# Graph attention with one flat table and masked differences in 16 bits, in a four-block graph network

**Trace summary.** One profiled execution on the slowest core, in us unless ns is written; L12 is line 12 of the kernel. 1 busy time (PEld: TensorE's weight loads), 2 busy tenths in 40 slices (PEclk: granted clock), 3 DMA queues, 4 the chain that ended last, 5 costly groups with the idle time before them and its releaser, 6 DMA issues.

```text
span 1039.1 us, 12880 instructions
## 1 busy us (share of the span) xinstructions
PE 954.8 (92%) x4849; PEld 548.8 (53%) x4849; DVE 604.8 (58%) x1052; ACT 389.9 (38%) x578; POOL 10.4 (1%) x40
## 2 busy tenths in 40 slices
PE   4778999999999999999999998774899999958998
PEld 3556566556655655665566565442344444424565
DVE  6994532262235875443544458877577777776522
ACT  7441511231131114344244334420776677614200
POOL 3000000000000000000000000000000000000000
PEclk9899999999999999999999999987899999988999
DMA  5230032112212230322223110012000000006011
GB/s 195 40 58 16 1 106 51 38 73 50 51 22 82 51 62 1 102 51 42 81 41 51 23 40 1 1 31 82 3 0 1 1 0 1 1 0 112 1 51 51
DMA packets 80038, 43.25 MB, mean 42 GB/s; under 512 B 74720, under 2 KB 74720, under 8 KB 78048
## 3 DMA queue, kind: packets, MB, share of 16 engines
q1 hardware_dynamic: 79968, 42.28, 16.2%
HBM read 21.30 MB, written 2.62 MB: 23 GB/s over the span
## 4 chain that ended last, share of the span: by engine, by line
PE 77%; DVE 18%; ACT 3%; issue 1%; DMA 1%; SPq 0%; DVEq 0%
PE rst L1218 31%; PE agg L1123 29%; PE agg L1266 14%; DVE AH L730 3%; DVE WV L937 2%; DVE HN L727 2%; DVE WV L861 1%; DVE tds L868 1%; PE rst L1290 1%; PE agg L1095 1%; DVE WV L638 1%; DVE HN L680 1%; DVE X L653 1%; DVE HN L850 1%; DVE stat L656 1%
## 5 line engine op out<-in xcount | busy, mean ns | idle before, releaser
L1123 PE MATMUL agg<-AT,HN 125*128 125x417 bf16 (+1 forms) x1680 | 302.3, 341 | 14.5 <-DVE HN L680 13.4
L1123 PEld LDWEIGHTS agg<-AT,HN 125*128 125x128 f16 (+1 forms) x1680 | 163.4, 98 | 149.9 <-DVE HN L680 13.6
L1218 PE MATMUL rst<-WV,HT 128*125 128x512 f16 x840 | 194.1, 381 | 0.0
L1218 PE MATMUL rst<-WV,HN 128*125 128x512 f16 x840 | 192.7, 379 | 0.0
L1266 PE MATMUL agg<-WV,HN 125*65 125x512 f32 (+1 forms) x480 | 176.0, 517 | 6.2 <-DVE WV L937 6.2
L937 DVE SCALAR_TENSOR_TENSOR WV<-WV,fac,AT 125x1250 f32<-125x1250 f32 x80 | 121.0, 1521 | 57.4 <-PE agg L1266 47.9
L1218 PEld LDWEIGHTS rst<-WV,HN 128*125 128x125 f16 x840 | 114.7, 136 | 66.6
L1218 PEld LDWEIGHTS rst<-WV,HT 128*125 128x125 f16 x840 | 115.0, 138 | 65.5 <-issue 1.2
L519 ACT ACTIVATE WV<-HN,fac 125x1250 f32<-125x1250 f32 x80 | 113.9, 1429 | 51.6 <-DVE WV L937 51.6
L1266 PEld LDWEIGHTS agg<-WV,HN 125*65 125x65 f32 x480 | 64.1, 138 | 109.0 <-issue 94.8
L638 DVE SCALAR_TENSOR_TENSOR WV<-rst,unscale,BB 125x512 f32<-125x512 f32 x70 | 52.6, 751 | 115.8 <-PE rst L1218 115.5
(11 more groups left out here) (161 smaller groups left out, 593.1 us busy)
## 6 DMA issues: line engine op xcount, KB each, us to landing
RW<-weights SPq DMA_DIRECT2D x15, 1024.0 KB, 6.8
X<-x SPq DMA_DIRECT2D x5, 512.0 KB, 7.0
out<-X SPq DMA_DIRECT2D x10, 256.0 KB, 2.0
BB<-biases SPq DMA_DIRECT2D x8, 256.0 KB, 3.6
HT<-HN SPq DMA_TRANSPOSE x70, 3.1
HN<-attn SPq DMA_DIRECT2D x2, 256.0 KB, 3.4
WV<-edges SPq DMA_DIRECT2D x1, 313.0 KB, 3.0
abias<-attn_b SPq DMA_DIRECT2D x1, 4.0 KB, 3.5
```

The source lines that it names most:

```text
L1123: ins = nc.tensor.matmul(agg[:, 0, 512 * i:512 * i + hi - lo], HP[0:P, k, w, bass.ds(128 * f, 128)], counts[0:P, k, lo:hi], start=(start a ...
L1218: ins = nc.tensor.matmul(out_ap, sides[s][:, w, k, (128 if s == 0 else P) * m:(128 if s == 0 else P) * m + P], weights16[s][:, v, k, :], s ...
```

**Starting point.**

| what | value |
|---|---|
| time, median of 3 runs | 1041.28 us |
| profiled execution: its own time | 1040.96 us |
| profiled execution: span | 1039.1 us |
| TensorE busy | 954.8 us (92%) |
| VectorE busy | 604.8 us (58%) |
| ScalarE busy | 389.9 us (38%) |
| chain that ended last | PE 77%, DVE 18%, ACT 3% |

**Task.**

```python
# attention block, h = relu(layernorm(x)), 8 heads of 64
for i in range(8):
    Wx = h @ Ws[i] + Wb[i]
    s = Wx[dst] @ a_w[i, :64] + Wx[src] @ a_w[i, 64:] + a_b[i]
    s = leaky_relu(s, 0.2)
    alpha = segment_softmax(s, dst)              # exp(s - max) / sum
    outs.append(segment_sum(alpha[:, None] * Wx[src], dst))
x = x + stack(outs, axis=1).reshape(n, 512)
```

**Change tried.** The factored exponent is split: with `c` = 1 where the score of an edge is at least zero, the weight is `(flat) + c * (steep - flat)` up to a factor of the target. Instead of an f32 matrix of weights for each head, the kernel makes a bf16 matrix of masked counts, which is now the stationary operand. The moving operand is a table in f16, a high and a low part, of two variants of the projected features (64 and a column of denominators each, so 130 columns). The sum over all edges of the flat variant is formed once for all heads from the plain counts (`base_of`, 260 columns a product). The target then lies on the partitions, so there is no copy and no turning of a head's sums. Eight of ten masks are made by ScalarE (`relu(row * BIG-scaled)`) and VectorE (`min` with the counts, in bf16), two (`BY_VECTOR`) by VectorE in one step. Score rows go over a DRAM tensor by DMA and are loaded to all partitions.

Also moved: the scores are computed by TensorE from folded weights (made in layer 2's tile loop, which is unrolled for it); in the tile loop of stage 6 the normalisation goes to ScalarE and eight of the ten low parts to GpSimd; after the last head, sums, statistics and features go by PSUM bank, in four steps; the weights of stage 8 are loaded after the last head's sums, no longer after the projection; stationary operands of the layers have 128 columns, not 125; `WIDE` is 12, not 40.

```diff
-WIDE = 40.0
+WIDE = 12.0
+BIG = 2.0 ** 40
+BY_VECTOR = (4, 9)
+ALL_BANKS = [(0, 3, 3), (3, 1, 1)]
+BY_BANK = [(0, 1, 3), (1, 1, 3), (2, 1, 3), (3, 1, 1)]
...
# GpSimd, stage 6
+            for m in range(T - 2):
+                pool.wait_ge(s_hi, T * 6 + m + 1)
+                nc.gpsimd.tensor_tensor(HP[0:P, m, 1, :], Vb[0:P, m % 2, :], HP[0:P, m, 0, :], ALU.subtract).then_inc(s_hp, 1)
...
# ScalarE
+            def load_rows(h):
+                if h >= 2:
+                    act.wait_ge(s_r, masks_by_scalar(T * (h - 1)))
+                    act.wait_ge(s_cm, T * (h - 1))
+                nc.scalar.dma_start(rows[:, h % 2, :], td_dram[h:h + 1, :].broadcast_to([128, N])).then_inc(s_rows[h % 2], 16)
+
+            def excess(h, k):
+                if k in BY_VECTOR:
+                    return
+                act.wait_ge(s_rows[h % 2], 16 * (h // 2 + 1))
+                if h >= 2:
+                    act.wait_ge(s_unit, T * (h - 1))
+                nc.scalar.activation(mask(h, k)[0:P, 0:N], rows[0:P, h % 2, :], ACT.Relu, bias=fac[0:P, 4, k, h:h + 1]).then_inc(s_r, 1)
...
# VectorE
+            def masked_counts(j):
+                h, k = divmod(j, T)
+                c = mask(h, k)[0:P, 0:N]
+                if k in BY_VECTOR:
...
+                    nc.vector.scalar_tensor_tensor(out=c, in0=rows[0:P, h % 2, :], scalar=fac[0:P, 0, k, h:h + 1], in1=AT[0:P, k, :],
+                                                   op0=ALU.is_ge, op1=ALU.mult).then_inc(s_cm, 1)
+                    return
+                dve.wait_ge(s_r, masks_by_scalar(j + 1))
+                nc.vector.tensor_tensor(c, c, AT[0:P, k, :], ALU.min).then_inc(s_cm, 1)
+
+            def add_head(h, group, fl):
...
+                dve.wait_ge(s_unit, T * h + b)
+                fl(nc.vector.tensor_tensor(sh, of(WX[0:P, a:b, h, :]), sums[:, :, :, 1, :], ALU.subtract))
+                fl(nc.vector.tensor_tensor(SH[0:P, a:b, :], SH[0:P, a:b, :], fac[0:P, 3, a:b, h].unsqueeze(2).broadcast_to([P, b - a, 65]),
+                                           ALU.mult))
+                fl(nc.vector.tensor_tensor(sh, sh, sums[:, :, :, 0, :], ALU.add))
+                fl(nc.vector.tensor_scalar(den[0:P, a:b], SH[0:P, a:b, DH], 1e-30, kinv[0:P, h:h + 1], ALU.max, ALU.mult))
+                fl(nc.vector.reciprocal(den[0:P, a:b], den[0:P, a:b]))
+                fl(nc.vector.tensor_tensor(SH[0:P, a:b, 0:DH], SH[0:P, a:b, 0:DH], den[0:P, a:b].unsqueeze(2).broadcast_to([P, b - a, DH]),
+                                           ALU.mult))
+                to = X[0:P, a:b, DH * h:DH * h + DH]
+                nc.vector.tensor_tensor(to, to, SH[0:P, a:b, 0:DH], ALU.add).then_inc(s_post, b - a)
...
+            def edge_weights_masked():
...
+                for t in range(T):
+                    if t + 1 < T:
+                        weighted(T + t + 1)
+                    dve.wait_ge(s_pr, T + t + 1)
+                    table_low(T + t)
+                    masked_counts(2 * t)
+                    masked_counts(2 * t + 1)
+                    dve.wait_ge(s_bt, t + 1)
+                    nc.vector.tensor_copy(WX[0:P, t, :, :].rearrange("p (b h) n -> p b (h n)", b=2), base_of(t)[0:P]).then_inc(s_be, 1)
...
+                for h in range(HEADS - 1):
+                    for group in ALL_BANKS:
+                        add_head(h, group, fl)
+                    if h + 2 < HEADS:
+                        for k in range(T):
+                            masked_counts(T * (h + 2) + k)
+                normalise_sums(lambda group: add_head(HEADS - 1, group, fl))
...
# TensorE
             def attend():
...
+                pe.wait_ge(s_tab, T)
+                pe.wait_ge(s_fac, 1)
+                for t in range(T):
+                    if t >= 4:
+                        pe.wait_ge(s_be, t - 3)
+                    for k in range(T):
+                        for half in range(2):
+                            for w in range(2):
+                                ins = nc.tensor.matmul(base_of(t)[:, half].rearrange("p (h n) -> p h n", n=65),
+                                                       ATf[0:P, N * k + P * t:N * k + P * t + 128],
+                                                       table(k)[0:P, w, 4 * half:4 * half + 4, 1, :],
+                                                       start=(k == 0 and w == 0), stop=(k == T - 1 and w == 1))
+                    ins.then_inc(s_bt, 1)
+                pe.wait_ge(s_be, T)
                 for h in range(HEADS):
...
+                    if h >= 2:
+                        pe.wait_ge(s_post, T * (h - 1))
+                    for t in range(T):
+                        for k in range(T):
+                            if t == 0:
+                                if h == 0:
+                                    pe.wait_ge(s_tab, T + k + 1)
+                                pe.wait_ge(s_cm, T * h + k + 1)
+                            for w in range(2):
+                                ins = nc.tensor.matmul(ps[:, 4 * (h % 2) + t // 3, 130 * (t % 3):130 * (t % 3) + 130],
+                                                       mask(h, k)[0:P, P * t:P * t + 128],
+                                                       table(k)[0:P, w, h].rearrange("p s n -> p (s n)"),
+                                                       start=(k == 0 and w == 0), stop=(k == T - 1 and w == 1))
+                        ins.then_inc(s_unit, 1)
```

More of the change, by code:

```diff
@@ L39 @@
 SLOPE = 0.2
-WIDE = 40.0
+WIDE = 12.0
+BIG = 2.0 ** 40
+DEN = 2.0 ** 14
+SLOT = 1256
+BY_VECTOR = (4, 9)
+TABLE = 1040
+RAW = 2080
 RATIO_MAX = 50.0
@@ L78, in first, with masks_by_scalar @@
     return T * sum(table[:e])
+def masks_by_scalar(j):
+    return sum(i % T not in BY_VECTOR for i in range(j))
 def averaging(e):
@@ L161, in gnn_kernel @@
         den = sb("den", [128, T], F32)
+        gatc = sb("gatc", [128, 64], F32)
+        shift_c, sigma, kinv, longest, offset2, halved = (gatc[:, a:b] for a, b in ((0, 16), (16, 24), (24, 32), (32, 40), (40, 48), (48, 56)))
+        genf = gatc[:, 56:57]
         WV = sb("WV", [128, 6 * N], F32)
@@ L267, in gnn_kernel @@
         s_one = sem("ones_beside_projections")
+        s_att = sem("attention_vectors_loaded")
+        s_wg = sem("projection_weights_preloaded")
+        s_wac = sem("folded_weights_ready")
+        s_sqg = sem("projection_weights_squared")
+        s_cnp = sem("column_norms_in_psum")
+        s_cnr = sem("column_norms_read")
+        s_sps = sem("scores_in_psum")
+        s_td = sem("target_scores_scaled")
+        s_tdp = sem("target_score_rows_in_psum")
+        s_tdc = sem("target_score_rows_ready")
+        s_tdw = sem("target_score_rows_in_memory")
+        s_rows = [sem("target_score_rows_of_even_heads_loaded"), sem("target_score_rows_of_odd_heads_loaded")]
+        s_pr = sem("weighted_projection_ready")
+        s_ph = sem("table_high_parts_ready")
+        s_tab = sem("table_parts_ready")
+        s_dent = sem("denominator_columns_ready")
+        s_bt = sem("flat_sums_ready")
+        s_be = sem("flat_sums_stored")
+        s_cm = sem("masked_counts_ready")
+        s_unit = sem("masked_sums_ready")
+        s_post = sem("masked_sums_read")
         s_sc = sem("scores_ready")
@@ L333, in _ @@
                     sp.wait_ge(s_hp, T * e)
[L334 to L338, removed]
+                if e != GAT_E:
+                    sp.dma_start(BB[:, :], biases[e - 1:e, :].broadcast_to([128, D])).then_inc(s_b, 16)
+                else:
+                    sp.wait_ge(s_tdc, 1)
+                    sp.dma_start(td_dram.rearrange("h (t n) -> (h t) n", t=T), td_rows[0:T * HEADS, :]).then_inc(s_tdw, 16)
             for m in range(T):
@@ new lines, in attention @@
+            def attention():
+                act.wait_ge(s_wx, T)
+                load_rows(0)
+                load_rows(1)
+                for i in range(T):
+                    table_high(T + i)
+                    excess(2 * i // T, 2 * i % T)
+                    excess(2 * i // T, 2 * i % T + 1)
+                    if i in (HALF - 1, T - 1):
+                        load_rows(2 + i // HALF)
+                for h in range(2, HEADS):
+                    for k in range(T):
+                        excess(h, k)
+                    if h + 2 < HEADS:
+                        load_rows(h + 2)
@@ new lines, in rectified @@
+            def rectified(groups):
+                for g, (q, nq, nr) in enumerate(groups):
+                    a, b = 3 * q, 3 * q + nq * nr
+                    act.wait_ge(s_var, g + 1)
+                    nc.scalar.activation(moments[0:P, a:b, 2], moments[0:P, a:b, 1], ACT.Sqrt).then_inc(s_dev, 1)
+                    act.wait_ge(s_shift, T + b)
+                    for m in range(a, b):
+                        if m >= 4:
+                            act.wait_ge(s_hp, T * GAT_E + m - 3)
+                        nc.scalar.activation(VT[0:P, m % 4, :], X[0:P, m, :], ACT.Relu, bias=moments[0:P, m, 3:4],
```

(150 more changed lines are left out.)

342 lines of the change are left out of this document (192 added, 150 removed).

**Estimate beforehand.** The prediction took TensorE's f32 products in the attention's head loop as the bound. Its terms put the attention's end at about 911 us against 948, 37 saved; layer 6 gives about 4 more: 1000 us, between 974 and 1023.

**Outcome.** New time over old: 0.9658, so faster.

The kernel with the change takes 1005.82 us (median; 1005.40 to 1006.71), the kernel before 1041.29 us beside it: a ratio of 0.9658, 95% interval 0.9641 to 0.9675, so 35.5 us less. The forecast was 1000 us, 974 to 1023.

A forecast was written before the change was run, and what follows sets the result against it.

The forecast's parts named there:

- What bounded the kernel: Attention's head loop: TensorE bound it, busy 186.5 of 194 us on f32 products; 16-bit ones make 132 us of 187.
- The price of a product: TensorE in the attention: 55 ns for a product of 130 columns, 110 ns for 260; 11 us a head.
- VectorE as the new limit: Heads 2 to 7: VectorE needs 15.5 us a head, six heads 93 us, where TensorE would need 66.
- The 16-bit minimum: VectorE's masks in the heads: a `min` over 1250 elements costs 0.75 us, at 0.55 ns an element.
- the projection and the first tables: Ahead of the attention's flat sums: they run from 684 until 720 us.
- six heads at VectorE's pace: Attention after head 0: six VectorE-bound heads run from 774 until 870 us.
- the attention's last features: Behind the six heads: last head's additions, statistics and low parts by bank, from 870 until about 911 us.
- The flat sums: Start of the attention: 400 flat products cost about 44 us on TensorE, done by 763 us.
- Layer 6's loop: Layer 6's tile loop: relieved of two VectorE steps per tile, it gives about 4 us more.
- Stage 8's weights: Behind the attention: the later load of stage 8's weights should still hide.
- The wide branch: Attention: source scores spread to the threshold of 12, maxima and exponentials run, about 1300 us; chance of slower overall 0.08.

**Why the prediction was right, and what it missed.**

- **What bounded the kernel.** The prediction said that f32 products on TensorE set the pace of the attention's heads, and that 16-bit products would lift it. This is the main cause of the gain, and it was shown: with only these products turned to bf16 in the kernel before, and nothing of the new layout, the kernel took 998.4 us where it took 1042.4, and a head 18.6 us where it took 23.7. So the copies and turnings of a head's sums, which the new layout avoids, weren't what the time hung on. The new layout gives a part of its products to precision: a second, low part of every table makes 2000 masked and flat products. No run had the new layout with f32 products.
- **The price of a product.** The estimate was 55 ns for 130 columns and 110 ns for 260, from short and long products in the trace of before. Measured: 200 products of head 0 in 11.43 us (57.1 ns each), 40 flat ones in 4.56 us (114 ns). The Trainium skill, page "TensorE: Matmul & The Clock Gate", section "Back-to-back issue gap", gives N/2.4 + 2.5 ns at full clock as the gap of an isolated product, an estimate of 56.7 and 110.8 ns by it: the trace agrees at 130 columns and is 3 ns higher at 260. The same section says that this is too low for a stream of weight loads and short products, and gives 81 ns for such a pair at 128 columns. That isn't borne out here: each of the 200 products has its own weight load.
- **VectorE as the new limit.** Forecast: 15.5 us a head for heads 2 to 7, TensorE needing 11. Measured: 14.95, with VectorE busy for 72.2 of 75 us. Halving TensorE's masked products took off only 2.8 us and left the 14.95 as they were; making VectorE's part lighter (no mask in one step of 1.51 us, ten minima of 0.80) brought a head to 13.76 us and the kernel to 997.6. So the limit is VectorE, and the two masks that it makes alone cost 1.2 us a head. In that lighter kernel ScalarE is level with VectorE: VectorE waits 0.24 us a head for it.
- **The 16-bit minimum.** Forecast 0.75 us for 1250 elements, from the one-hot step's 0.55 ns an element; measured 0.72 us from one to the next and 0.80 for one alone. The Trainium skill, page "VectorE: DVE Perf Modes", section "The perf-mode tier table (the rule you actually need)", gives `tensor_tensor` twice the rate when all is bf16 in SBUF; the trace agrees: the bf16 minimum takes 0.64 ns an element (804 ns for 1250), an f32 `tensor_tensor` of a head's additions 1.32 (770 ns for 585).
- **The term that was most too small.** The prediction gave 36 us to the projection and the first tables (684 to 720); the kernel before starts its projection at 680.35, so by that mark it is 39.7. Measured: 49.1, from 677.93 to 727.01. The forecast left out that TensorE stands idle at the end of it, for 11.4 us, while VectorE writes the tables, two steps of 0.69 us and 1.33 us in all for a tile. No run shortened this, so what it is worth isn't shown.
- **The terms of the sum, and luck.** With the 4 us of layer 6 taken off each mark, the forecast had the tables at 716, the flat sums done at 759, head 0 at 770, six heads at VectorE's pace at 866, the attention's last features at 907 and the end at 1000. Measured: 727, 774, 786, 875, 912 and 1004.6, the span. So the forecast was 16 us short by head 0, and from there its terms were too high: 96 us for 90, and 41 for 37. (Its sum also used 43 and 96 us for what it had just priced at 44 and 93.) That errors of both signs left 6 us at the end is luck.
- **What was missed in layer 2.** The prediction had no term for the unrolled loop of layer 2. There the new column norms made TensorE wait 2.9 us for VectorE before stage 3, and everything after came 5.7 us later; 1.7 of them are a slower block behind the wait, which another execution with the same wait didn't have. With the norms in a free PSUM bank, and so without the wait, the kernel took 1002.3 us and not 1005.8.
- **The clock.** The flat sums were put at 43 us and took 47.3. Ten tiles at the later 4.56 us would be 45.6; the first took 6.2. They begin behind 11.4 us in which TensorE stood idle, and their first 28 products took 4.97 us where the next 28 took 3.35, with a granted clock of 0.62 until 731.5 us and 1.00 afterwards, so in part at the lower of the clock's two levels (1.2 against 2.4 GHz).
- **Layer 6's loop.** Forecast: about 4 us from two VectorE steps fewer per tile. From the layer's first product to the turning of the eighth tile it took 59.9 us (614.42 to 674.27) where it took 64.2 (608.76 to 673.00): 4.4 us less, and the forecast holds. Six of the seven distances between the eight tiles' turnings are now 5.96 to 6.03 us, where before the shortest took 6.23, although the new chain goes through GpSimd, whose subtraction takes 1.20 us where VectorE's took 0.69. Up to the projection's first product the stretch is 8.1 us shorter, but in part because two tiles' turnings, and no longer one, stand behind that point.
- **Stage 8's weights.** The prediction let their later load hide. It does: no wait of TensorE behind the heads is ended by a DMA.
- **The wide branch.** The prediction named a spread of scores over the new threshold of 12 as the strongest way to a slower kernel, 1300 us. It didn't come: the trace shows the masked branch.

**What to carry to other kernels.**

Ask first what the product on the critical engine costs in its type: three f32 products of a source tile took 2.1 us, the same in bf16 0.72, and this edit alone, at less precision, took 44 us off the kernel, more than the whole change's 35.5. When a faster engine hands the pace to another, each new step must be priced by that engine's stream: here ten masks and two groups of seven additions a head, on VectorE, decide, and work moved to it to relieve ScalarE (two one-step masks) cost 1.2 us a head. The same holds ahead of the loop: the tables that the faster products read were made by VectorE while TensorE stood idle for 11.4 us. A small new result in PSUM belongs in a bank that the next stage doesn't write at once.

**What the runs showed of the hardware.**

- Products of 130 columns with a weight load of 128 columns each keep up 57.1 ns from one to the next (200 in 11.43 us). At the rate of the 512-column products, 12 in 2.59 us or 0.42 ns a column, 130 columns would be 54.8 ns. So a product and its weight load cost about 2 ns beyond its columns at this width.
- The same wait of 2.9 us of TensorE was followed by a block of 120 products of 23.30 us in two executions, with a granted clock that fell from 1.00 to 0.66 for 5 us in the changed kernel's, and by one of 21.63 us in a third, with the clock at 1.00 throughout. Without the wait the block took 21.62. So such a wait cost 2.9 us or 4.6, by the execution.
- A lower granted clock can be free, and need not be. With half of the masked products the clock in the heads was 0.73 and not 0.95, and a head took 14.95 us all the same. In the 16-bit kernel before (0.71) it wasn't free: there three products took 1.25 us late in a head where they took 0.72 earlier, and VectorE waited up to 1.2 us a head for them. In both stretches TensorE waited between short bursts.
- GpSimd's subtraction of 512 elements (f32 less f16) took 1.15 us in seven of eight cases and 1.51 in one, 1.20 in the mean, against VectorE's 0.69. Two of the eight ran at the same time as a VectorE step with two tensors over 512 elements. In one of them (665.47 and 665.81 us) the VectorE step took 1.37 us where its like took 0.75; in the other (629.25 and 629.00) it was GpSimd's that took 1.51. That the two engines got in each other's way there is read from the times alone; no run set it apart.
